# Eight stages, one slot grid: reordering the work inside each slot of every engine

**Profiler page.** One profiled execution on the slowest core, in us unless ns is written; L12 is line 12 of the kernel. 1 busy time (PEld: TensorE's weight loads), 2 busy tenths in 40 slices (PEclk: granted clock), 3 DMA queues, 4 the chain that ended last, 5 costly groups with the idle time before them and its releaser, 6 DMA issues.

```text
span 1124.9 us, 21059 instructions
## 1 busy us (share of the span) xinstructions
PE 915.9 (81%) x8018; PEld 776.4 (69%) x8018; DVE 695.5 (62%) x1291; ACT 367.3 (33%) x663; POOL 317.2 (28%) x352
## 2 busy tenths in 40 slices
PE   3589988787777678778877999997678874799998
PEld 2466665566666566656656999995566653799997
DVE  4468777646665567887775554536766767454443
ACT  2136554444222222233434332233222321332332
POOL 4202222224568474211111112100154443330000
PEclk9779998898898989898888999999777887899999
DMA  8745541001100002455440000022454445100000
GB/s 227 232 139 157 147 119 55 12 11 38 48 20 1 1 1 66 131 152 163 120 123 1 2 1 1 1 57 51 82 113 85 86 90 82 33 15 20 10 20 20
DMA packets 148580, 76.78 MB, mean 68 GB/s; under 512 B 108992, under 2 KB 139712, under 8 KB 148480
## 3 DMA queue, kind: packets, MB, share of 16 engines
q1 hardware_dynamic: 139376, 65.47, 23.1%
q0 software_dynamic: 1424, 4.98, 1.5%
q10 hardware_dynamic: 7680, 4.98, 1.5%
HBM read 45.77 MB, written 29.36 MB: 67 GB/s over the span
## 4 chain that ended last, share of the span: by engine, by line
PE 58%; DVE 26%; issue 7%; ACT 4%; SPq 2%; DMA 1%; POOL 1%; ACTq 0%; DVEq 0%; POOLq 0%
PE SC L380 17%; PE pb L380 8%; PE OT L380 8%; PE pa L380 4%; DVE mx L1315 3%; PE OT L2173 3%; PE OT L1890 3%; DVE OS L1488 2%; PE SC L1843 2%; PE SC L1872 2%; PE OT L2088 2%; PE SC L2161 2%; DVE pr L1576 2%; PE pa L2356 2%; DVE m L1574 2%
## 5 line engine op out<-in xcount | busy, mean ns | idle before, releaser
L380 PE MATMUL SC<-xT_h,w_h 128*128 128x256 f32 x512 | 148.3, 290 | 13.8 <-DVE xT_l L1737 11.5
L380 PE MATMUL SC<-xT_l,w_h 128*128 128x256 f32 x512 | 146.4, 286 | 0.0
L380 PE MATMUL SC<-xT_h,w_l 128*128 128x256 f32 x512 | 145.7, 285 | 0.0
L380 PEld LDWEIGHTS SC<-xT_h,w_h 128*128 128x128 f32 x512 | 98.4, 192 | 17.0 <-DVE xT_l L1737 15.1
L380 PE MATMUL OT<-w,Qs 128*128 128x256 f32 x768 | 102.9, 283 | 2.2 <-DVE Qs L1747 1.4
L1315 DVE TENSOR_REDUCE mx<-SC 128x4 f32<-128x1024 f32 x64 | 78.1, 1220 | 42.0 <-PE SC L1843 41.6
L380 PEld LDWEIGHTS SC<-xT_h,w_l 128*128 128x128 f32 x512 | 98.5, 192 | 0.0
L380 PEld LDWEIGHTS SC<-xT_l,w_h 128*128 128x128 f32 x512 | 98.2, 192 | 0.0
L380 PEld LDWEIGHTS OT<-w,Qs 128*128 128x128 f32 x768 | 95.1, 189 | 4.2 <-issue 2.6
L1743 DVE TENSOR_TENSOR hidden_f<-SC,silu_gate 128x512 f32<-128x512 f32 x64 | 44.1, 689 | 85.5 <-ACT silu_gate L1199 85.5
L1747 DVE TENSOR_TENSOR Qs<-hidden_f,Qs 128x512 fp32r<-128x512 f32 x64 | 45.2, 707 | 44.7 <-ACT Qs L1207 44.7
(11 more groups left out here) (424 smaller groups left out, 2592.2 us busy)
## 6 DMA issues: line engine op xcount, KB each, us to landing
Qs<-q_stack SPq DMA_DIRECT2D x56, 128.0 KB, 2.8
k_stack<-KT_h SPq DMA_DIRECT2D x16, 256.0 KB, 2.4
k_stack<-KT_l SPq DMA_DIRECT2D x16, 256.0 KB, 3.1
q_stack<-QT_h SPq DMA_DIRECT2D x16, 256.0 KB, 2.2
q_stack<-QT_l SPq DMA_DIRECT2D x16, 256.0 KB, 2.8
o_groups<-b_O ACTq DMA_DIRECT2D x8, 512.0 KB, 3.0
Qs<-q_stack SPq DMA_DIRECT2D x56, 64.0 KB, 2.9
Ks<-k_stack SPq DMA_DIRECT2D x28, 128.0 KB, 3.0
```

Source lines behind the costliest of these rows:

```text
L380: ins = pe.matmul(out_ap, left[a], right[b], start=first and n == 0, stop=last and n == len(terms) - 1, **more)
```

**Timings so far.**

- median of 3 runs: 1123.61 us (1122.81 to 1127.87)
- profiled execution, its own time: 1126.71 us
- its span, first to last instruction: 1124.9 us
- busy share of PE, DVE, ACT, POOL: 81%, 62%, 33%, 28%
- mean granted PE clock: 0.896 of full
- DMA moved: 76.78 MB in 148580 packets

**Computes.**

```python
x = x + L0_attn_a(layernorm(x))   # A0S: 16 heads of 16, softmax(q k^T / 4) v, then Wo
x = x + L0_ffn(layernorm(x))      # F1:  x (W * scale)^T + bias
x = x + L0_attn_b(layernorm(x))   # B0:  4 heads of 64, softmax over tokens, biases
x = x + L0_ffn(layernorm(x))      # F3:  as F1
x = x + L1_attn_a(layernorm(x))   # R1:  retention, 16 heads, decaying causal mask, no softmax
x = x + L1_ffn(layernorm(x))      # F5:  silu(x W1) * (x W3), Hadamard, W2 (hidden 1024)
x = x + L1_attn_b(layernorm(x))   # B1:  per token, attention between 32 half heads
x = x + L1_ffn(layernorm(x))      # F7:  as F5
```

**Modification.** It changes only where steps stand, not what they compute. Four kinds of edits:

1. In each slot, on every engine, B0 and F3 stand ahead of A0S and F1 (PE had F1, A0S, B0, F3; it now has B0, F3, F1, A0S).
2. B1: both `scores` of a batch stand first in slot 0 on PE, both `less_maximum` first in slot 0 on DVE; the exponentials and `weights_of` follow at slots 1 and 2 instead of 3 and 4, the loads of Q and K a slot or two earlier.
3. B0: `v_out` moves one slot earlier on PE for batches 4 to 7 (ahead of `x_turned`), and on DVE ahead of `heads_out`; the second `heads_out` and `a_low` move one slot later.
4. R1: the K projection and all that follows it up to its store stand one slot later; `x_high` first on ACT, `a_low` after `masked` on DVE.

```diff
@@ -419,3 +419,3 @@
 
-        def together(eng, at, order=tuple(START)):
+        def together(eng, at, order=(B0, F3, A0S, F1, R1, F5, B1, F7)):
 
@@ -568,3 +568,3 @@
                                     store(b, "ql", "qstore", "qload", QT, q_dram)
-                                for b in due(g, -10):
+                                for b in due(g, -9):
                                     store(b, "kl", "kstore", "kload", KT, k_dram)
@@ -622,2 +622,4 @@
                         def at_slot(g):
+                            for b in due(g, -8):
+                                load_q(b)
                             for b in due(g, -7):
@@ -626,4 +628,2 @@
                                 load_out(b)
-                            for b in due(g, -7):
-                                load_q(b)
                             for b in due(g, 2):
@@ -967,2 +967,4 @@
                     if ret:
+                        for b in due(g, -15):
+                            x_high(b)
                         for b in due(g, -8):
@@ -985,7 +987,5 @@
                             a_high(b)
-                        for b in due(g, -15):
-                            x_high(b)
                         for b in due(g, -13):
                             q_high(b)
-                        for b in due(g, -11):
+                        for b in due(g, -10):
                             k_high(b)
@@ -1131,4 +1131,12 @@
                 def at_slot(g):
+                    for b in due(g, 0):
+                        probs(b, 0)
+                    for b in due(g, -8):
+                        load_k(b)
                     for b in due(g, 8):
                         turned(b)
+                    for b in due(g, -16):
+                        high(b, x_pair(s, b), pa, "xT", "vp", 1, "xh")
+                    for b in due(g, 1):
+                        probs(b, 1)
                     for h in range(TT):
@@ -1136,8 +1144,4 @@
                             heads_out(b, h)
-                    for b in due(g, 1):
-                        probs(b, 0)
                     for b in due(g, 9):
                         store_out(b)
-                    for b in due(g, -16):
-                        high(b, x_pair(s, b), pa, "xT", "vp", 1, "xh")
                     for b in due(g, 18):
@@ -1146,8 +1150,4 @@
                         out(b, "qp", "qstore", b1_qt, pb, "qev")
-                    for b in due(g, -6):
-                        load_k(b)
                     for b in due(g, -13):
                         out(b, "kp", "kstore", b1_kt, pa, "kev")
-                    for b in due(g, 3):
-                        probs(b, 1)
                     for b in due(g, -12):
@@ -1380,4 +1380,2 @@
                     if ret:
-                        for b in due(g, 26):
-                            a_low(b)
                         for b, r in running(g, 0):
@@ -1386,5 +1384,7 @@
                             x_low(b)
+                        for b in due(g, 26):
+                            a_low(b)
                         for b in due(g, -12):
                             low(b, QT, pb, "qh", "ql")
-                        for b in due(g, -10):
+                        for b in due(g, -9):
                             low(b, KT, pa, "kh", "kl")
@@ -1504,2 +1504,8 @@
                             maximum(b, t)
+                    for b in due(g, -5):
+                        if b >= 4:
+                            v_out(b)
+                    for b in due(g, -4):
+                        if b < 4:
+                            v_out(b)
                     for b in due(g, 5):
@@ -1509,5 +1515,5 @@
                     for c in range(CT):
-                        for b in due(g, 10 + 2 * c):
+                        for b in due(g, 10 + 3 * c):
                             heads_out(b, c)
-                    for b in due(g, 13):
+                    for b in due(g, 14):
                         a_low(b)
@@ -1519,4 +1525,2 @@
                         low(b, b0_Q, pb, "qh", bq, "ql")
-                    for b in due(g, -4):
-                        v_out(b)
                     for b in due(g, -21):
@@ -1602,11 +1606,13 @@
                 def at_slot(g):
+                    for h in range(TT):
+                        for b in due(g, 0):
+                            less_maximum(b, h)
                     for b in due(g, 24):
                         residual(b)
-                    for b in due(g, -16):
-                        low(b, x_pair(s, b), pa, "xh", "xl")
                     for b in due(g, 1):
-                        less_maximum(b, 0)
-                    for b in due(g, 2):
                         weights_of(b, 0)
-                        less_maximum(b, 1)
+                    for b in due(g, -15):
+                        low(b, x_pair(s, b), pa, "xh", "xl")
+                    for b in due(g, 2):
+                        weights_of(b, 1)
                     for b in due(g, 18):
@@ -1615,4 +1621,2 @@
                         square_sums(b)
-                    for b in due(g, 4):
-                        weights_of(b, 1)
                     for b in due(g, -20):
@@ -2108,2 +2112,5 @@
                             attend(b, c)
+                    for b in due(g, -6):
+                        if b >= 4:
+                            v_out(b)
                     for b in due(g, -13):
@@ -2204,2 +2212,5 @@
                 def at_slot(g):
+                    for h in range(TT):
+                        for b in due(g, 0):
+                            scores(b, h)
                     for b in due(g, 24):
@@ -2214,5 +2225,2 @@
                             attend(b, h)
-                    for h in range(TT):
-                        for b in due(g, h):
-                            scores(b, h)
                     for b in due(g, 18):
@@ -2380,3 +2388,3 @@
                     at[s] = ffn1(s, turn)
-            together(pe, at, (F1, A0S, B0, F3, R1, F5, B1, F7))
+            together(pe, at, (B0, F3, F1, A0S, R1, F5, B1, F7))
```

More of the change, by code:

```diff
@@ L1602, in at_slot @@
                 def at_slot(g):
+                    for h in range(TT):
+                        for b in due(g, 0):
+                            less_maximum(b, h)
                     for b in due(g, 24):
                         residual(b)
-                    for b in due(g, -16):
+                    for b in due(g, 1):
+                        weights_of(b, 0)
+                    for b in due(g, -15):
                         low(b, x_pair(s, b), pa, "xh", "xl")
-                    for b in due(g, 1):
-                        less_maximum(b, 0)
                     for b in due(g, 2):
-                        weights_of(b, 0)
-                        less_maximum(b, 1)
+                        weights_of(b, 1)
                     for b in due(g, 18):
```

**Outcome.** Faster: a run takes 3.2% less time than it did.

| | before | changed | ratio, 95% interval |
|---|---|---|---|
| median of 4 runs each | 1123.21 us | 1087.90 us (1083.03 to 1091.31) | 0.9677 (0.9629 to 0.9725) |
| again, on another chip (11 and 6 runs) | 1129.05 us | 1087.93 us (1085.04 to 1091.59) | 0.9644 (0.9608 to 0.9680) |

The account below looks back on a forecast made before the run. B1 and B0 were taken to be bound by how PE and DVE hand over to each other. -23 - 16 - 3 = -42 us against 1126.7 gave 1084.7, or 1082 us for the median of runs; range 1058 to 1112.

Parts of the forecast that it names:

- B1, -23: B1: running scores ahead of turned gains 27 us over seven batches, less a cost at the end, net -23 us.
- Chained they close over two batches: (16.7 + 24.8) / 2 = 20.8 us a batch: B1: DVE-to-PE loop of 16.7 us and PE-to-DVE loop of 24.8 us alternate, giving 20.8 us a batch.
- The +4 at B1's end: From B1's last scores to F7: F7's first products wait for x_low, so 20.9 us becomes 24.8.
- B0, -16: B0: V made and copied earlier shortens the way from attend to y_out; -16 us, bounds -29 and -6.
- the 29 us worked out: B0: full gain summed over seven batches, 4 x 4.8 + 3 x 3.4 us, of which a bit over half was taken.
- my sum of 7.3 us: B0, V of batches 4 to 7: new way from end of attend to y_out, 7.3 us instead of 12.15.
- R1, -3: R1: K projection one slot later is covered by masking, removing its waits; -3 us, bounds 0 and -9.
- Slots 55 to 102, 0: Slots 55 to 102: stages swap places and nothing is removed, so 0 us; bounds -8 and rival 3.
- rival 3: Slots 55 to 102: 22 of B0's ACT-to-DVE hand-overs become waits before A0S's maxima; 48 us, 1130 us; chance 0.06.
- Rival 1: B1: POOL's power blocks DVE's subtraction, +3.0 us in the first loop, 10 us less gain, 1092 us; chance 0.1.
- What would show it: Signs in B1, B0, R1, F5, F7: B1 scores about 21 us apart, clock above 0.85, waits for V and K gone.
- the 5 us a batch named as a sign of being wrong: B1: square_sums waiting 5 us and more a batch would show the forecast wrong.

Follow-up runs that it names:

- turned_first: Changed kernel with ACT's copy of the turned weights ahead of the next batch's exponential and the six K transfers in B1; ratio 0.9610 to the kernel before.
- k_behind: Changed kernel with only ACT's six K transfers moved behind the copy of the turned weights in B1; ratio 0.9571 to the kernel before.
- combined: Changed kernel with B0's second heads_out and a_low back, POOL's row bias and reciprocal root ahead of B1's clip, K transfers behind the store; 1066.88 us, ratio 0.9458.
- v_alone: Changed kernel with B0's second heads_out and a_low back in their old slots; ratio 0.9573 to the kernel before.
- old_order: Changed kernel with the old order of the stages within a slot on every engine; ratio 0.9627 to the kernel before.

**Why the prediction held, and where it didn't.**

Forecast 1082 us in a range of 1058 to 1112; measured 1087.9. By the trace the -42 came out as -35.4: B1 gave 17 where 23 were forecast, what stands before R1's first residual 12 where B0 was to give 16, R1 6 where it was to give 3. That the total is near is in part luck: R1's surplus covers half of what B1 lacks. The forecast's terms against the trace:

- **B1, -23**: -20.1, and +3.0 in F5's last slots. Alone -20.7 net. The mechanism (scores ahead of `turned`, no wait of `y_out` for V) is right, and that wait (18.9 us in four waits before) is gone from the list. **The step that failed is "Chained they close over two batches: (16.7 + 24.8) / 2 = 20.8 us a batch".** By residuals a batch takes (980.06 - 821.52) / 7 = 22.6. The scores are 21.0 us apart in the mean, which looks like the forecast's number and isn't: in the middle they are 23.8, and only the first two and the last distance are shorter. The chaining overlooked that ACT's program is part of the chain: with b_DT behind the next batch's exponential, a chain through the trip to DRAM closes over one batch, and runs in 23.4 us. turned_first and k_behind showed that this stood on the path (4 to 6 us of B1). They did not show that 20.8 would be reached: combined got to 21.2, and what holds B1 there is open.
- **The +4 at B1's end** was too small as it was worked out: the distance from the last scores to F7 was to go from 20.9 to 24.8 and went to 31.6, +10.7, because the last scores ran ahead of the chain (15.1 us after the ones before) and the chain still had to come round. Between scores the seven batches gave 173.0 - 147.0 = 26, nearly the forecast's 27; the two terms together make -15.3, not -23. By residuals nothing was lost at the end: F7's first comes 19.2 us ahead of B1's last in both traces.
- **B0, -16**: R1 first came 14.6 us sooner in the mean of five. The size is right for a wrong reason. Most of the 29 us worked out were there to be had: without the later `heads_out` R1 first came 26 to 28 us sooner (532.25 to 506.04 in combined and 504.46 in v_alone), and B0's own last residual 22 us sooner (461.93 to 439.56 and 439.92), against 13 in the mean of the five. I had discounted them for A0S, F1 and the last batches; what took them was the edit that I had counted as helpful, the later reciprocal, which put its 2.2 us and `a_low` between `max_low` and `y_out`. They stood in my sum of 7.3 us, but against no loss: the sum took it that nothing else was worse for the move, and PE waits there at every batch.
- **R1, -3**: -6.1, inside the bounds. K's wait of the earlier trace rows is gone from the list.
- **Slots 55 to 102, 0**: not to be told from nothing (old_order). DVE's waits at B0's low parts from 184 to 306 us went from 16.8 to 19.7 us, not up by the 48 of rival 3; F1's layer norm of batch 6 waited 3.9 us for POOL's power behind the split of W1, a little over the 3 at most that I had named; A0S ended 5 us later in the trace. From 184 to 306 us PE was busy 97.5 us after and 98.1 before, at a granted clock of 0.90 and 0.85.
- **Rival 1**: POOL's power (838.24, 5.62 us) covers the whole subtraction at 840.96, which took 1.23 us; the same line outside took 1.22 to 1.30. It blocks nothing, as the earlier trace rows said. Against that stands the Trainium skill, "SBUF — State Buffer", section "Who interferes with whom", by which a two-input DVE instruction and a SBUF-reading GpSimd one exclude each other: it holds in this case for POOL's work on 128 x 2048 (a DVE subtraction of 0.69 us became 2.58) and not for the 128 x 32 power. The layer norm that went from 0.73 to 4.19 us is no such instruction: it is a TENSOR_SCALAR with one full tile and two narrow columns as inputs. The forecast took its 3.10 us in the earlier trace rows for a case of the two-input rule, and so they are no evidence for it.
- **What would show it**: the wait of `y_out` gone, yes; `square_sums` waiting for squares, yes, but 34.0 us in 7 waits, nearly the 5 us a batch named as a sign of being wrong; scores about 21 us apart, in the mean yes (21.0), batch by batch no; clock over 0.85 in B1, no (0.82), in combined 0.90; F7 unchanged, yes, F5 not quite.

**What to carry over.**

When two pipelined loops are said to close over two batches, walk every engine's program once around each loop: one in-order copy queued behind the next batch's work can close a chain over one batch. Then judge by the distances batch by batch, since a mean over seven hides short ones at the ends. Issues of transfers count in that walk as compute does: 2.1 us of K loads on ACT were worth 0.7%, and moving them along the loop only moved the stall. And time an edit made of two moves in two halves: in B0 the whole brought 15 us at R1's first residual, and one half alone 26 to 28.

**Unexpected.**

POOL's elementwise instructions slow a DVE instruction with SBUF inputs, the long ones (128 x 2048) four- to sixfold, while its 5.6 us power beside it costs nothing. Short ones do it too: in the kernel before, the product at 811.80 us took 2.24 instead of 1.23 beside POOL's row bias of 1.26. Moving a long POOL job by five slots moved the loss to another DVE instruction, and put a reciprocal root that DVE needs behind it. And executions of programs that are the same up to there differed by up to 9 us at R1's first residual (513.35 to 522.13), as much as a whole part of this change is worth, so single traces were used for where a wait lies and runs in number for what it costs.
